# The second layer's exponential on ScalarE, moved in front of the tick's copies out of PSUM

**Profiler page.** The page is one execution under the profiler, slowest core; times in us unless marked ns, Lnnn a source line. Parts: engine busy times, 40 slices in busy tenths (PEclk is TensorE's granted clock), DMA queues, the critical chain, the costliest instruction groups (busy, mean ns, idle before and its releaser), DMA issues.

```text
span 1199.2 us, 26006 instructions
## 1 busy us (share of the span) xinstructions
PE 1003.0 (84%) x8388; PEld 690.6 (58%) x8388; DVE 1019.4 (85%) x3185; ACT 753.9 (63%) x1690; POOL 758.2 (63%) x1096
## 2 busy tenths in 40 slices
PE   4566889899898989899898989989798989988873
PEld 2334556565665656565665656566565656665642
DVE  3889888999989898998989899998989899996333
ACT  1554658575766757576665858576675757675541
POOL 3735645675866767676775767586775767675551
PEclk9688999999999999999999999999999999999997
DMA  6400000000000000100000010000000010000000
GB/s 204 144 27 29 17 17 17 30 14 24 27 20 29 20 18 14 37 14 21 30 21 17 17 33 14 24 26 21 29 21 17 14 36 14 7 27 8 13 8 7
DMA packets 25839, 33.83 MB, mean 28 GB/s; under 512 B 3394, under 2 KB 23146, under 8 KB 25706
## 3 DMA queue, kind: packets, MB, share of 16 engines
q1 hardware_dynamic: 25706, 32.18, 8.7%
HBM read 22.97 MB, written 1.64 MB: 21 GB/s over the span
## 4 chain that ended last, share of the span: by engine, by line
PE 54%; DVE 22%; issue 11%; POOL 6%; ACT 5%; DMA 1%; SPq 0%; POOLq 0%; DVEq 0%; another core or an unknown queue 0%; ACTq 0%
PE PA L428 13%; PE PB L428 11%; PE TB L465 8%; DVE R L1120 8%; DVE V L1099 8%; PE S L428 7%; PE C L428 5%; PE S0a L428 4%; PE S0b L428 4%; ACT XE L838 2%; POOL WT L1191 2%; DVE nb L1029 2%; DVE stats L935 1%; POOL rstd L1168 1%; POOL XN L1172 1%
## 5 line engine op out<-in xcount | busy, mean ns | idle before, releaser
L1120 DVE MATCH_REPLACE8 R<-V,R 128x361 f32<-128x361 f32 (+1 forms) x624 | 318.5, 516 | 0.0
L1099 DVE MAX8 V<-R 128x8 f32<-128x361 f32 (+1 forms) x624 | 300.2, 518 | 2.5
L1191 POOL TENSOR_TENSOR WT<-E,ER 128x361 f32<-128x361 f32 (+1 forms) x208 | 197.9, 956 | 123.6 <-ACT ER L769 123.5
L747 ACT ACTIVATE PT<-TB 128x384 f32<-128x384 f32 (+1 forms) x416 | 198.6, 477 | 94.2 <-PE TB L465 92.8
L428 PE MATMUL S<-K,QB 128*128 128x361 f32 (+1 forms) x424 | 165.7, 479 | 16.9 <-POOL K L1235 13.9
L1029 DVE TENSOR_REDUCE nb<-S 128x1 f32<-128x361 f32 (+1 forms) x196 | 101.3, 517 | 81.4 <-PE S L428 81.3
L465 PE MATMUL TB<-ident_sb,WT 128*128 128x128 f32 (+1 forms) x624 | 105.6, 279 | 35.8 <-POOL WT L1191 35.2
L465 PE MATMUL TB<-ident_sb,E 128*128 128x128 f32 (+1 forms) x624 | 105.1, 278 | 29.1 <-ACT E L909 21.4
L1205 POOL TENSOR_SCALAR nb<-V 128x1 f32<-128x1 f32 (+1 forms) x208 | 37.8, 191 | 140.8 <-DVE V L1099 131.8
L769 ACT ACTIVATE ER<-R,nb 128x361 f32<-128x361 f32 (+1 forms) x208 | 122.9, 595 | 1.5 <-DVE R L1120 1.5
L909 ACT ACTIVATE E<-S,nb 128x361 f32<-128x361 f32 (+1 forms) x196 | 110.4, 563 | 20.6 <-DVE nb L1029 19.1
(11 more groups left out here) (165 smaller groups left out, 2165.0 us busy)
## 6 DMA issues: line engine op xcount, KB each, us to landing
ctxT<-in_ctxT SPq DMA_DIRECT2D x32, 361.0 KB, 3.1
KS<-KP SPq DMA_DIRECT2D x32, 180.5 KB, 2.2
PT<-in_w_up SPq DMA_DIRECT2D x4, 704.0 KB, 5.8
PT<-in_w_down SPq DMA_DIRECT2D x8, 256.0 KB, 3.7
Xin<-in_x SPq DMA_DIRECT2D x16, 100.0 KB
QR<-QR SPq DMA_DIRECT2D x32, 50.0 KB, 1.9
out<-X SPq DMA_DIRECT2D x16, 100.0 KB
PT<-in_w_down SPq DMA_DIRECT2D x8, 96.0 KB, 3.9
```

The costliest lines, as they stand in the source:

```text
L747: last = nc.scalar.activation(dst, src, func if bias is None else ACT.Identity, **({} if bias is None else {"bias": bias}))
L1099: ins = nc.vector.max(out=V8[0:n, q, r, :], in_=src)
L1120: ins = nc.vector.match_replace(out=r_of(t)[0:n, :], in_to_replace=V8[0:n, q, r, :], in_values=src, imm_value=GONE)
L1191: nc.gpsimd.tensor_tensor(WT[q][0:n, 0:KEYS], E[q][0:n, :], ER[q][0:n, :], ALU.subtract).then_inc(w0_ready, 1)
```

**Old kernel.**

- time, median of 3 runs: 1203.57 us
- profiled execution: its time / its span: 1201.27 us / 1199.2 us
- TensorE matmul busy: 1003.0 us (84%)
- VectorE busy: 1019.4 us (85%)
- ScalarE busy: 753.9 us (63%)
- GpSimd busy: 758.2 us (63%)
- mean granted TensorE clock: 0.97
- chain that ended last: PE 54%, DVE 22%, issue 11%, POOL 6%, ACT 5%

**Computes.**

```python
x = x + L0_xattn(layernorm(x), ctx)      # scores -> top 32 -> softmax -> @ V -> Wo
x = x + L0_ffn(layernorm(x))             # 2 of 8 experts, and a shared one
x = x + L1_xattn(layernorm(x), ctx, ctx) # rope, softmax over all 361 keys, Wo
x = x + L1_ffn(layernorm(x))             # both sides on a block-scaled grid

# L1_xattn, the part that the change touches
scores = einsum('bhqd,bhkd->bhqk', Q, K) / scale
attn = softmax(scores, axis=-1)
out = einsum('bhqk,bhkd->bhqd', attn, V)
```

**Change tried.** In an odd tick of ScalarE the wait for the row maximum of tile t and the exponential of that tile are issued before `work(st, k)` and the copies of transposed weights, where they had been issued after them. The instructions and their number stay the same; the exponentials of the first layer (`exp_rest`, `exp_all`) still come first.

```diff
                     if k % 4 in (1, 2) and att0 and 2 * (k // 4) + k % 4 - 1 < NT:
                         exp_all(att0, 2 * (k // 4) + k % 4 - 1)
+                    if att1 and k % 2 == 1 and k // 2 < NT:
+                        t = k // 2
+                        n, q = rows_of(t), alt(att1, t)
+                        act.wait_ge(nb1_ready, att1.n(NT, t + 1))
+                        nc.scalar.activation(E1[q][0:n, 0:KEYS], s1_bank(st, t)[0:n, 0:KEYS], ACT.Exp, bias=nb1[0:n, t:t + 1]).then_inc(e1_ready, 1)
                     work(st, k)
                     if pt0_of(k) and st.batch(pt0_of(k)[1]):
                         read_weights(st, ("pt0", pt0_of(k)[0]), PT0, pt0_of(k)[0])
                     if att1 and pt1_of(k) is not None:
                         read_weights(st, ("pt1", pt1_of(k)), PT1, pt1_of(k))
-                    if att1 and k % 2 == 1 and k // 2 < NT:
-                        t = k // 2
-                        n, q = rows_of(t), alt(att1, t)
-                        act.wait_ge(nb1_ready, att1.n(NT, t + 1))
-                        nc.scalar.activation(E1[q][0:n, 0:KEYS], s1_bank(st, t)[0:n, 0:KEYS], ACT.Exp, bias=nb1[0:n, t:t + 1]).then_inc(e1_ready, 1)
```

**Effect.** The kernel now needs 4.6% more time.

With the exponential in front of the copies the kernel took 1261.05 us (median of 4 runs, 1259.89 to 1262.76), against 1202.78 us before (median of 4 runs, 1201.83 to 1205.47): a ratio of 1.0456, 95% interval 1.0424 to 1.0488. It is 58 us slower. The instructions are the same, 26006, and ScalarE was busy for as long as before (754.5 us of a span of 1258.5 us).

What follows compares the result with a forecast made beforehand. No single engine bounds the kernel; ScalarE's serving order counts. Delays of 2.7 and about 4 us make 6.7 a step, about half absorbed, leaving 3.4, about 48 us over 14 steps: 1203.6 + 48 = about 1252 us, range 1222 to 1280.

Steps and rivals of the forecast that it cites:

- Not an engine's load, but the order: Whole kernel: TensorE and VectorE wait in turn; ScalarE has time to spare, its serving order counts; no work removed.
- The maximum comes late in the tick: ScalarE: VectorE issues the row maximum last in its tick; the old wait was only 14.6 us because copies came first.
- The delay in ticks 5 and 13: Context copy 1.6 us later in tick 5, copies including expert inputs 1.1 us later in tick 13; 2.7 us a step.
- How much of a delay passes through: Per step: about half of the 6.7 us sum of copy delays is absorbed, leaving 3.4 us.
- an estimated 4 us of the other ticks: Odd ticks other than 5 and 13: 0 to 1 us delay each, together about 4 us.
- The reason given for the half: TensorE: when it lags it meets the exponential already done, so about half of 6.7 us is absorbed.
- The gain: TensorE's wait for the exponential before transposing it: 18.4 us over 14 steps, 1.3 us each, taken back inside the absorbed half.
- The other way that it named: VectorE runs ahead, maximum ready for ScalarE, copies lose little, 18.4 us of waiting vanish: about 1186 us; chance of faster 0.08.

**Why the prediction was right, and where its terms were off.**

The prediction was 1252 us in a range of 1222 to 1280, with slower at 0.87; the kernel took 1261 us.

The main cause is this. ScalarE works in order (a copy whose bank was full started 1.56 us later, behind an exponential that it doesn't depend on), so the wait for VectorE's row maximum and the exponential behind it now hold up the copies that TensorE multiplies or transposes next, and TensorE stands still until those copies come: for the copy of the context it waited 20.1 us in the whole trace, where it had waited 1.7. With the exponential in front only in the seven ticks with such copies (3, 5, 9, 11, 13, 23, 25) the kernel took 1259.22 us, ratio 1.0447 against the change's 1.0456, and a step at the full granted clock grew by 3.06 us of the change's 3.81. With it in front only in the six others the kernel took 1208.89 us, ratio 1.0027, and a step grew by 0.14 us. The remaining 0.6 us of a step appear only when both groups stand in front.

Waiting and the exponential both have a part in it. With the wait alone in front and the exponential left behind the copies the kernel took 1236.87 us (1.026), and a step at the full clock grew by 1.40 us. With the maximum taken half a tick sooner in four ticks the changed kernel fell from 1261 to 1236.24 us, 2.02 us of a step at the full clock. How the loss divides between the two is not settled by these runs.

**Not an engine's load, but the order.** The prediction said that TensorE and VectorE wait for each other in turn and that ScalarE, with time to spare, counts by the order in which it serves them. That held: ScalarE's busy time is 754 us before and after, and the time rose by 58 us.

**The maximum comes late in the tick.** It said that ScalarE had waited only 14.6 us for the maximum because copies filled the time, and would wait for it now. Between 100 and 1060 us of the trace, where the 14.6 us were read, it waits 110.8 us.

**The delay in ticks 5 and 13.** It put the copy of the context 1.6 us later and the copies of tick 13 1.1 us later. In tick 5 the copy came 1.56 us after the bank was full, and TensorE waited 1.25 us for it. In tick 13 TensorE's wait grew by 0.49 us, from 1.22 to 1.71 us.

**How much of a delay passes through.** It added 2.7 us of these two and an estimated 4 us of the other ticks, let half of the sum be absorbed, and came to 3.4 us a step. The step grew by 3.81 us at the full granted clock. With the exponential in front in ticks 5 and 13 alone it grew by 1.2 us, close to the half of 2.7. The reason given for the half, that a TensorE that lags meets the exponential already done, didn't show there: TensorE waited 21.3 us for the exponentials in that run against 21.4 before. What was made up appeared in tick 7, where the spacing of the row maxima shrank by 0.70 us. So for these two ticks the half was a lucky size: it came out, but not by its reason.

The others brought about 2.6 us, where half of 4 is 2.0. This is the term that was too small. Ticks 3 and 23, for which the prediction had no row, lengthened the spacing by 0.74 and 0.85 us, and they did so with the exponential in front in the seven ticks alone as well. Tick 7, which cost nothing by itself, no longer made up its 0.70 us once its exponential stood in front too. Fourteen steps of 3.81 us make 53 of the 58 us.

**What the sum left out.** The remaining 5 us lie outside the regular step: of the twelve steps in the middle three had a granted clock of 0.98 and two of these took 73.81 and 73.96 us instead of 72.12; the first and last steps, with a partly filled pipeline, grew by more than 3.81 us (61.38 to 65.52, and 61.75 to 66.77), at a lower clock as well (0.94 to 0.90, and 1.00 to 0.92). How much of that is the clock and how much the order isn't separated.

**The gain.** TensorE's wait for the exponential, 18.4 us between 100 and 1060 us before, vanished from that stretch, as the prediction said; it was taken back by the copies. The other way that it named, the maximum being there when ScalarE comes to it (about 1186 us; 1203.6 less 18.4 is 1185), didn't happen: the maximum was late in most ticks, 127 us in all.

**What to carry to other kernels.**

Before an instruction is moved forward on an engine that works in order, read when the thing it waits for arrives, and which engine uses what is then queued behind it: a wait in front of a copy that TensorE needs next is paid by TensorE, a wait in front of a copy that only empties a bank cost next to nothing here (1.0027) as long as the other ticks were left alone. A waiting time of the moved instruction that is small in its old place (14.6 us here) says little on the new one, because earlier work had filled it. And the tick with the longest wait isn't the one with the largest price: with the exponential in front only where a copy empties a bank, ScalarE waited 2.50 us (median) in tick 7 and the spacing there grew by 0.01 us, and of two delays of 2.7 us together only 1.2 us reached the step. So look at every tick whose copy is used at once.

**What I had not expected of the hardware.**

Steps of one program, with the same instructions, ran at different granted clocks of TensorE: a step of the kernel with the exponential between the copies took 68.86 us at a clock of 1.00 and 74.81 us at a mean of 0.91 in the same run. In an earlier step of that run the clock stood at its lower level, 1.2 GHz, for the 9 us from 309 to 318 (stretches of 3 us; busy us and instructions of PE, PEld, DVE, ACT, POOL; granted clock; DMA share, GB/s):

```profile
303.00:306.00 3.00, 1.53 (x9) 0.78 (x7) 3.00 (x11) 2.70 (x6) 2.50 (x6) 1.00 0.31 123
306.00:309.00 3.00, 2.17 (x28) 1.52 (x29) 3.00 (x10) 0.89 (x3) 2.72 (x5) 0.60 0.00 0
309.00:312.00 3.00, 3.00 (x9) 1.89 (x9) 2.98 (x9) 1.40 (x3) 3.00 (x3) 0.50 0.00 0
312.00:315.00 3.00, 2.80 (x13) 2.55 (x12) 1.31 (x7) 0.28 (x2) 0.27 (x1) 0.50 0.00 0
315.00:318.00 3.00, 2.54 (x8) 2.10 (x9) 0.00 (x0) 0.70 (x2) 1.37 (x2) 0.50 0.00 0
```

Before it fell TensorE had been busy for 1.53 of 3 us. Of the twelve middle steps none was below the full clock in the kernel before, three in the changed kernel and nine with the wait alone in front, in one trace of each; whether the order of the instructions brings this about is not shown. So runs of this kernel are best compared by steps at the same granted clock, and by the median time beside them.
